# A graph layer's input reloaded from a scratch copy, in one transfer per window of rows

**Profile.** One profiled execution on the slowest core, in us unless ns is written; L12 is line 12 of the kernel. 1 busy time (PEld: TensorE's weight loads), 2 busy tenths in 40 slices (PEclk: granted clock), 3 DMA queues, 4 the chain that ended last, 5 costly groups with the idle time before them and its releaser, 6 DMA issues. The chain is left out here.

```text
span 2754.9 us, 25342 instructions
## 1 busy us (share of the span) xinstructions
PE 1685.9 (61%) x6320; PEld 1264.6 (46%) x6320; DVE 1345.7 (49%) x3338; ACT 1011.5 (37%) x2407; POOL 1776.2 (64%) x1810
## 2 busy tenths in 40 slices
PE   0520028887777660267777767887778787787008
PEld 0420015554444440145555456666667666676006
DVE  8998826665999687413210032333332333333356
ACT  6620024454333330134454322444443434443106
POOL 1000646777777777777777777777777777777730
PEclk9965559999555575589986669999999999999559
DMA  4002383333333585433333311111111111111408
GB/s 113 0 8 69 120 254 89 103 102 119 96 98 106 157 268 158 107 103 98 99 103 105 105 32 43 40 29 42 42 42 42 27 42 42 42 42 42 163 5 322
DMA packets 105180, 249.10 MB, mean 90 GB/s; under 512 B 34526, under 2 KB 53768, under 8 KB 102026
## 3 DMA queue, kind: packets, MB, share of 16 engines
q0 software_dynamic: 72464, 135.26, 19.3%
q1 hardware_dynamic: 31194, 111.35, 11.4%
q10 hardware_dynamic: 1440, 1.57, 0.2%
HBM read 183.12 MB, written 61.79 MB: 89 GB/s over the span
## 5 line engine op out<-in xcount | busy, mean ns | idle before, releaser
L1432 POOL DMA_INDIRECT a_rows<-tab_gat,a_stage x760 | 728.6, 959 | 236.6 <-issue 231.2
L1225 POOL DMA_INDIRECT row_buf<-tab_gnn,tile_lists x557 | 556.4, 999 | 190.4 <-issue 164.0
L1404 PE MATMUL sum_ps<-row_buf,Dr 128*128 128x256 f32 x1114 | 427.8, 519 | 306.1 <-DMA row_buf<-tab_gnn,tile_lists 305.5
L1623 PE MATMUL yp<-room 128*128 128x256 f32 x1568 | 412.2, 425 | 179.4 <-ACT room L1646 179.4
L1404 PEld LDWEIGHTS sum_ps<-row_buf,Dr 128*128 128x128 f32 x1114 | 253.8, 252 | 452.7 <-DMA row_buf<-tab_gnn,tile_lists 271.3
L1256 ACT ACTIVATE Dr<-cst,tile_lists 128x128 f32<-128x128 f32 x833 | 254.4, 388 | 542.7 <-PE sum_ps L1404 522.7
L1623 PEld LDWEIGHTS yp<-room 128*128 128x128 f32 x1568 | 334.4, 216 | 252.1 <-ACT room L1646 187.3
L1613 PE MATMUL hid<-XT,room 128*128 (+2 forms) x1600 | 353.3, 377 | 11.9 <-PEq L1067 11.9
L1225 POOL DMA_INDIRECT room<-tab_gnn,tile_lists x276 | 275.9, 1000 | 95.1 <-issue 74.1
L1613 PEld LDWEIGHTS hid<-XT,room 128*128 128x128 f32 x1600 | 301.0, 191 | 52.4 <-issue 11.9
L1458 DVE TENSOR_TENSOR a_e<-a_rows,kept 128x20 f32<-128x20 f32 x152 | 29.2, 192 | 526.0 <-DMA a_rows<-tab_gat,a_stage 520.2
(11 more groups left out here) (325 smaller groups left out, 2108.4 us busy)
## 6 DMA issues: line engine op xcount, KB each, us to landing
y_rest<-y_sb SPq DMA_DIRECT2D x24, 1024.0 KB, 4.0
XT<-y_rest SPq DMA_DIRECT2D x34, 512.0 KB, 13.1
src_rowsa<-room SPq DMA_DIRECT2D x32, 512.0 KB
a_rows<-tab_gat,a_stage POOLq DMA_INDIRECT x760, 2.4
X<-in_x SPq DMA_DIRECT2D x14, 784.0 KB, 18.4
row_buf<-tab_gnn,tile_lists POOLq DMA_INDIRECT x557, 2.8
room<-y_rest SPq DMA_DIRECT2D x14, 512.0 KB, 15.5
tab_gnn<-X SPq DMA_DIRECT2D x7, 896.0 KB, 7.2
```

The source lines that it names most:

```text
L1225: pool.indirect_dma_start(rows[t % ROWS], None, tab_gnn, row_index(idx_i, t)).then_inc(landed[t % ROWS // 2], 16)
L1404: pe.matmul(ps[w % 3], Dr[:, t % (2 * BATCH_D), :], rows[t % ROWS], start=(j == 0), stop=(j == TPW - 1)).then_inc(summed, 1)
L1432: pool.indirect_dma_start(rows[:, q, r, :], None, tab_gat, row_index(stage[:, q, :], r)).then_inc(landed[q], 16)
L1623: mm = pe.matmul(yp[e_][:, v, :], hh[:, e_, k, v * P:(v + 1) * P], w2_sb[:, e_, k, :], start=(k == 0), stop=(k == FT - 1))
```

**Timings so far.**

| | before |
|---|---|
| median of 3 executions | 2755.9 us |
| the profiled execution | 2756.74 us |
| its span in the profile | 2754.9 us |
| busy: TensorE / VectorE / ScalarE / GpSimd | 1685.9 / 1345.7 / 1011.5 / 1776.2 us |
| gathers of tab_gnn (L1225), busy | 556.4 + 275.9 us in 557 + 276 |
| HBM read / written | 183.12 / 61.79 MB |

**Computes.**

```python
edge_index = jnp.stack([src, dst])
xn = _layernorm(x, axis=-1)
x = x + _L0_gnn_ref(xn, W, edge_index) + _L0_mix_ref(xn[None], ...)[0]
x = x + _L0_ffn_ref(_layernorm(x, axis=-1)[None], ..., edge_index_2)[0]

def _L0_gnn_ref(x, W, edge_index):
    src, dst = (edge_index[0], edge_index[1])
    h = x @ W
    ...
    norm = deg_inv_sqrt[src] * deg_inv_sqrt[dst]
    msgs = h[src] * norm[:, None]
    return jax.ops.segment_sum(msgs, dst, num_segments=N)
```

**Patch.** The input is copied once, DRAM to DRAM, into a scratch tensor x_again during the first stage, on the queue of SyncE behind the loads of x and ahead of the weights gnn_w. The reload at the end of the second stage goes. In its place the queue of SyncE issues, as the first thing of the third stage, one transfer for each of the 49 windows, of 127 partitions x 1 KB, and for 27 of them another of a single row for partition 127. The seven semaphores of the groups stay, with new totals. Each old group was three transfers (112 partitions, 15 partitions, and the last partition where it has nodes) in rows of 7 KB. A branch for inputs with long edge lists, which these inputs do not take, is rearranged too.

```diff
@@ -138,6 +138,9 @@
     def x_signal(g):
         return 48 if LAST > g * GROUP else 32
 
+    def x_total(g):
+        return x_signal(g) + 16 * GROUP + 16 * max(0, min(GROUP, LAST - g * GROUP))
+
     def row_index(tile, w):
         return bass.IndirectOffsetOnAxis(ap=tile[:, w:w + 1], axis=0)
 
@@ -146,6 +149,7 @@
 
 
     tick = [lambda us: None]
+    x_again = nc.dram_tensor("x_again", [NODES, D], F32).ap()
     y_last = nc.dram_tensor("y_last", [P, EXPERTS * D], F32).ap()
     y_rest = nc.dram_tensor("y_rest", [PAIRS, P, 2 * EXPERTS * D], F32).ap()
 
@@ -665,7 +669,7 @@
         te["tile_spot"], te["tile_src"] = (accf[:, i * F:i * F + SPREAD * P] for i in (6, 7))
 
         filled, dis_in, dis_root, dis_ok = sems("filled", "dis_in", "dis_root", "dis_ready")
-        gw_in, h_mm, h_kept = sems("gw_loaded", "h_product", "h_kept")
+        gw_in, h_mm, h_kept, x_copied, x_passed = sems("gw_loaded", "h_product", "h_kept", "x_copied", "x_passed")
         gw = Mx
 
         scope()
@@ -689,16 +693,18 @@
                 for p0, p1 in ((0, EVEN), (EVEN, n)):
                     sp.dma_start(to[p0:p1, 0:EDGES_GNN // n], rows_of[p0:p1, :]).then_inc(s, 16)
 
-        def load_x(sp, signals):
-            for g in range(W // GROUP):
-                s = slice(g * GROUP, (g + 1) * GROUP)
-                e = min(LAST, (g + 1) * GROUP)
-                xv = x[0:FULL * W, :].rearrange("(p w) d -> p w d", w=W)
-                for p0, p1 in ((0, EVEN), (EVEN, FULL)):
-                    sp.dma_start(X[p0:p1, s, :], xv[p0:p1, s, :]).then_inc(signals[g], 16)
-                if e > g * GROUP:
-                    sp.dma_start(X[FULL:P, g * GROUP:e, :],
-                                 x[FULL * W + g * GROUP:FULL * W + e, :].unsqueeze(0)).then_inc(signals[g], 16)
+        def x_group(g, of):
+            s = slice(g * GROUP, (g + 1) * GROUP)
+            e = min(LAST, (g + 1) * GROUP)
+            xv = of[0:FULL * W, :].rearrange("(p w) d -> p w d", w=W)
+            parts = [(X[p0:p1, s, :], xv[p0:p1, s, :]) for p0, p1 in ((0, EVEN), (EVEN, FULL))]
+            if e > g * GROUP:
+                parts.append((X[FULL:P, g * GROUP:e, :], of[FULL * W + g * GROUP:FULL * W + e, :].unsqueeze(0)))
+            return parts
+
+        def load_x(eng, g, of, signal):
+            for here, there in x_group(g, of):
+                eng.dma_start(here, there).then_inc(signal, 16)
 
         def x_landed(eng, signals, g, times=1):
             eng.wait_ge(signals[g], times * x_signal(g))
@@ -720,10 +726,13 @@
                 sp.dma_start(cst[:, :], consts).then_inc(c_in, 16)
                 sort_sync(sp, te, load_gnn)
                 sp.wait_ge(x_zero, 1)
-                load_x(sp, s_in)
+                for g in range(W // GROUP):
+                    load_x(sp, g, x, s_in[g])
+                sp.dma_start(x_again, x).then_inc(x_copied, 16)
                 for c in range(2):
                     sp.dma_start(gw[:, c, :], gnn_w[c * P:(c + 1) * P, :]).then_inc(gw_in, 16)
                 swap_sync(sp, te)
+                sp.wait_ge(x_copied, 16)
 
             @block.gpsimd
             def _(pool):
@@ -909,7 +917,8 @@
         passes = nc.values_load(passes_i[0:1, 0:1], min_val=1, max_val=SORTED // (TPW * P) + 2)
         with nc.If(passes > 1):
             for g in range(W // GROUP):
-                x_landed(nc.sync, s_in, g, 2)
+                load_x(nc.sync, g, x_again, x_passed)
+            nc.sync.wait_ge(x_passed, sum(x_signal(g) for g in range(W // GROUP)))
             with nc.Fori(1, passes):
                 nc.all_engine_barrier()
                 nc.gpsimd.dma_reset(range(lo, hi))
@@ -970,6 +979,12 @@
                             dve.wait_ge(te["pass_summed"], w + 1)
                             at = flat(X[:, ds(w, 1), :])
                             dve.scalar_tensor_tensor(at, pass_ps[:, :], at_dis[:, 0:1], at, ALU.mult, ALU.add).then_inc(te["pass_added"], 1)
+            nc.all_engine_barrier()
+            for g in range(W // GROUP):
+                for here, there in x_group(g, x_again):
+                    nc.sync.dma_start(there, here).then_inc(x_passed, 16)
+            nc.sync.wait_ge(x_passed, 2 * sum(x_signal(g) for g in range(W // GROUP)))
+            nc.all_engine_barrier()
         leave()
         leave()
 
@@ -1074,7 +1089,7 @@
 
                     w = sums[0]
                     if w % GROUP == 0:
-                        x_landed(dve, s_in, w // GROUP, 2)
+                        dve.wait_ge(s_in[w // GROUP], x_total(w // GROUP))
                     dve.wait_ge(summed, (w + 1) * TPW)
                     dve.scalar_tensor_tensor(X[:, w, :], ps[w % 3], dis[:, w:w + 1], X[:, w, :],
                                              ALU.mult, ALU.add).then_inc(added, 1)
@@ -1171,6 +1186,7 @@
 
                 def add_xm(g):
 
+                    dve.wait_ge(s_in[g], x_total(g))
                     for w in range(g * GROUP, (g + 1) * GROUP):
                         catch_up(APPLY_AT + APPLY_PACE * w)
                         dve.wait_ge(xm, w + 1)
@@ -1226,6 +1242,12 @@
                 sources_gpsimd(pool, ta, range(W - LATE, W))
             @block.sync
             def _(sp):
+                xv = x_again[0:FULL * W, :].rearrange("(p w) d -> p w d", w=W)
+                for w in range(W):
+                    g = w // GROUP
+                    sp.dma_start(X[0:FULL, w, :], xv[:, w, :]).then_inc(s_in[g], 16)
+                    if w < LAST:
+                        sp.dma_start(X[FULL:P, w, :], x_again[FULL * W + w:FULL * W + w + 1, :]).then_inc(s_in[g], 16)
                 sort_sync(sp, ta, load_gat)
                 swap_sync(sp, ta)
                 lists_sync(sp, ta, 2)
@@ -1741,7 +1763,7 @@
         def y_landed(eng, w):
 
             i = (w - PREFETCH) // BATCH
-            eng.wait_ge(y_more[i], 2 * x_signal(i) + 16 * min(BATCH, W - PREFETCH - i * BATCH))
+            eng.wait_ge(y_more[i], x_total(i) + 16 * min(BATCH, W - PREFETCH - i * BATCH))
 
         with nc.Block() as block:
             @block.sync
```

**After the run.** The kernel now needs 0.89% more time.

| | before | after |
|---|---|---|
| median of 4 executions | 2755.4 us | 2779.1 us (2777.6 to 2781.0) |
| ratio to before, 95% interval | | 1.0089 (1.0077 to 1.0101) |
| span of the profiled execution | 2754.9 us | 2779.2 us |
| HBM read / written | 183.12 / 61.79 MB | 189.52 / 68.19 MB |

The change costs 23.7 us. The direction was forecast, the size (115 us) and the range (2785 to 2955 us) were not met.

A forecast was written before the change was run, and what follows sets the result against it. The prediction took the GpSimd queue, one gather of 128 rows about every 1.28 us, to bound the kernel. It added 5 us at the start and 110 us at the second wait, 115 us: 2870 us, range 2785 to 2955.

The forecast's parts named there:

- The main cause: Reload at the start of the third stage: each transfer of 127 rows was assumed to lie on one DMA engine.
- both places: VectorE waits for the first seven windows (near 453 us, wanted at 431.36) and the second sort's edge lists (681.24 us).
- the rate of one engine: One DMA engine during the reload: 18.4 KB/us, gathers taking 6.4 of it; the reload drains at 12 KB/us.
- the length of the second stall: Second sort's edge lists behind 2.7 MB of reload: gathers run about 30 us, then everything stops; 110 us in the sum.
- a net figure: Start of the third stage: weights some 5 us sooner, first seven windows near 453 us, net cost about 5 us.
- What the change did gain: Start of the gathers, where GpSimd stood still 11.23 us: weights for VectorE's first step land some 5 us sooner.
- The strongest way to the other side: The 127 rows dealt over many engines, the 11.23 us stall mostly gone, 2748 us; chance of faster 0.12.

**Why the kernel became slower, and less than was forecast.**

The change took the kernel from 2755.4 to 2779.1 us. Loading x back through one DMA engine costs 38 us, and the rest of the edit gains 14.

**The main cause was forecast.** A transfer of 127 rows lies on a single DMA engine. The forecast assumed it without a row of the trace; the runs bear it out. In the changed kernel one window's 127 KB took 7 us. The reload was issued from 379.5 to 718.6 us, and between 500 and 600 us it used 5.2% of the sixteen engines, 0.83 of one. With each window cut into 112 and 15 rows and nothing else changed, the reload was issued by 430.3 us and the kernel took 2741.0 us in place of 2779.1; cut into 124 and 3 rows, a window took 1.84 us, a quarter, and the kernel 2744.3 us in one execution (the kernel before took 2760.3 beside it). So the one engine costs 38 us. The Trainium skill, "DMA: Bandwidth & Descriptors", section "Why a DMA increments its semaphore by 16 and not by 1", says that a copy goes to the largest number of engines up to 16 that divides the slowest dimension of both its sides, one for 127 partitions. The traces agree with that rule for 127 rows (7 us) and for 124 (1.84 us).

**Where the 38 us arise.** Twice VectorE waits, and both places were forecast. First it needs x for the first sum, and x lands 16.19 us too late. Later it needs the edge lists of the second sort, whose load stands behind the whole reload in the queue of SyncE: 46.09 us of waiting, in which TensorE runs out of free windows and GpSimd, which sets the pace, stalls for 25.17 us. With the edge lists put ahead of the last 14 windows, and the 127 rows kept, the kernel took 2754.0 us. So the second wait costs 25 us and the first, with what else the slow engine does, the other 13. GpSimd's own waits tell the same: between 379 and 760 us it waited 30.3 us for TensorE before the change and 51.9 after it, 21.6 more for 23.7 us of time; with 112 and 15 rows it waited 16.3, which is 14.0 less than before the change, and that kernel was 14.3 us faster.

**The step that failed: the rate of one engine, and with it the length of the second stall.** The forecast divided a measured rate by the DMA share and gave one engine 18.4 KB/us, 12 of them for the reload. The engine did far more: between 500 and 600 us it moved the reload's 1.83 MB and a sixteenth of the gathers' 9.97 MB, together 24.5 KB/us, of which 18.3 for the reload. A busy share is not a share of capacity. On that engine the packets of the reload add up to 0.83 and those of the gathers, if they are dealt evenly, to 0.34 of its time, 1.17 together, so packets overlap and a rate divided by the share is too low. The reload's packets by themselves were quicker too: 1.83 MB in 83 us of packet time is 22 KB/us. With 12 KB/us, 2.7 MB were to be left when the edge lists were asked for; at 18.3 KB/us the queue needed some 50 us more, from 681 to 731 us, which is 0.9 MB. Gathers were to run on for some 30 us and then stop; they did so at 714.5, 33 us after the edge lists were due to be asked for. The stall behind that was put at 110 us of the end time and is worth 25. With the measured rates the same working puts the first group at 435 us and leaves some 18 us of stall, an estimate near the 25.17 us measured, so the mechanism held and the size was wrong. The 110 has a slip in it as well: 2.3 MB at the assumed 20 KB/us, a rate that nothing had shown, take 115 us and not 90.

**The start: a net figure that came near by luck.** The first seven windows of x were put at 453 us and the weights 5 us sooner than before, for a net loss of 5 us. The first sum came at 435.70 us, 17 us before that, and the weights 12.5 us sooner. Both misses go the same way, and still the first sum was 4.3 us later than before the change. That early loss was gone by the fifth window (514.48 against 514.73 us), so against the kernel before the start cost nothing. A reload over many engines had its fifth sum at 501.56 us, so against that one the start costs 13 us.

**What the change did gain, and was forecast too small.** The rest of the edit is worth 14 us: the kernel with each window cut into 112 and 15 rows takes 2741.0 us against 2755.3. That gain comes from the many transfers in 1 KB rows and not from the later start of the reload, behind the barrier. With the seven old groups of 7 KB rows in the new place the kernel took 2766.7 us, 11 us more than before, because the weights then needed 32.8 us to land (21.1 before the change) and VectorE began at 422.16 us. With 1 KB rows spread over the engines they needed 7.6 us, and VectorE began at 397.24. From before to after the account is 11 us for the later start (with the scratch copy, which the runs don't separate from it), minus 26 for the short rows, plus 38 for the one engine: 24 us. Short rows in the old place of the reload were not tried. Why short rows crowd less is argued and not shown. The Trainium skill, "DMA: Bandwidth & Descriptors", section "Queues, rings and completion order", says that each DMA engine takes turns between its queues at packet granularity. The landings agree with turns by packets and not by bytes: between 380 and 430 us a packet of the reload carried 5.7 KB on average in 7 KB rows (6.40 MB in 1114 packets) and 0.8 KB in 1 KB rows (6.04 MB in 7337). The number of transfers differed too (18 and 125).

**The strongest way to the other side** was told as 2748 us if the rows were dealt over many engines. The 127 rows were not; dealt so by the cut into 112 and 15, they gave 2741.0.

**What to carry to other kernels.**

Look at the number of rows of every transfer. A number like 127, a prime, turned sixteen engines into one here, and an extra transfer for the remainder (112 + 15) costs an issue of 0.4 us where the one engine cost 7 us a window. Most of the bill for a slow transfer, 25 of 38 us, came from the next urgent load in the same queue, so look there, and put urgent loads ahead. A bulk load beside gathers that other work waits for did better here in many transfers of 1 KB rows than in a few of 7 KB rows.

**What the runs showed of the hardware.**

- One DMA engine moved 24.5 KB/us with the reload's 1 KB rows and the gathers on it (1.83 MB and a sixteenth of 9.97 MB in 100 us, the gathers taken as evenly dealt), above both what it reaches when all sixteen are full of 7 KB rows and gathers (252 GB/s, 15.8 KB/us each, in 390:400 before the change) and what rate over share gave (18.4).
- At about the same busy share, the engines moved more in 1 KB rows than in 7 KB rows: in 390:400 the kernel with 112 + 15 rows moved 326 GB/s at a share of 1.07, the one with seven groups 267 GB/s at 1.04.

```profile
390.00:400.00 10.00, 5.42 (x12) 3.03 (x12) 2.69 (x4) 2.85 (x9) 7.56 (x9) 0.58 1.07 326
```

```profile
390.00:400.00 10.00, 6.25 (x13) 3.55 (x14) 0.00 (x0) 0.00 (x0) 6.71 (x8) 0.50 1.04 267
```

These are the windows of the two kernels (the last three columns PEclk, DMA share, GB/s). Why the engines move less in long rows was not tried.
